# Graph attention with residual and layer norm: the softmax weighting of projected rows in 23 operations of one tile instead of five of up to six

**Profile.** The page is one execution under the profiler, slowest core; times in us unless marked ns, Lnnn a source line. Parts: engine busy times, 40 slices in busy tenths (PEclk is TensorE's granted clock), DMA queues, the critical chain, the costliest instruction groups (busy, mean ns, idle before and its releaser), DMA issues.

```text
span 1515.8 us, 23879 instructions
## 1 busy us (share of the span) xinstructions
PE 851.9 (56%) x6238; PEld 794.0 (52%) x6238; DVE 842.9 (56%) x3618; ACT 745.5 (49%) x1882; POOL 1150.8 (76%) x1185
## 2 busy tenths in 40 slices
PE   3768689769778877877888788884240000000000
PEld 3758678768778777876877787783230000000000
DVE  6058588777776875876877768855352202112100
ACT  3267466566655764765756647545044043042220
POOL 6777777777777777777777777777777777777776
PEclk9999999998998998999999979978565555555555
DMA  7266846747638558377377395532433414414211
GB/s 229 73 184 228 289 101 239 252 124 252 206 133 289 136 201 287 93 248 254 115 257 218 125 275 177 153 90 80 120 105 98 119 44 120 119 42 120 79 41 38
DMA packets 196778, 240.72 MB, mean 159 GB/s; under 512 B 70656, under 2 KB 173916, under 8 KB 192630
## 3 DMA queue, kind: packets, MB, share of 16 engines
q1 hardware_dynamic: 156865, 116.99, 26.2%
q0 software_dynamic: 37536, 71.50, 15.9%
q10 hardware_dynamic: 2277, 51.20, 8.4%
HBM read 142.61 MB, written 102.45 MB: 162 GB/s over the span
## 4 chain that ended last, share of the span: by engine, by line
DVE 20%; POOL 19%; PE 17%; ACT 12%; DMA 12%; issue 12%; SPq 7%; POOLq 1%; DVEq 0%; ACTq 0%
ACT xn L550 10%; POOL out_dram L387 8%; DMA xd<-in_x_dram,now 6%; POOL xs L368 6%; POOL xd L368 5%; SPq L294 4%; DMA xn<-z_dram 4%; DVE st L960 3%; PE hs_ps L447 3%; DVE same L860 3%; PE hs_ps L450 2%; PE sums L474 2%; PE sums L472 2%; DVE prev L870 2%; DVE zb L880 2%
## 5 line engine op out<-in xcount | busy, mean ns | idle before, releaser
L368 POOL DMA_INDIRECT xs<-in_x_dram,now x391 | 383.8, 982 | 122.4 <-issue 102.1
L368 POOL DMA_INDIRECT xd<-in_x_dram,now x391 | 384.0, 982 | 119.1 <-issue 115.8
L550 ACT ACTIVATE xn<-xn,nbias,rstd 128x128 f32<-128x128 f32 (+1 forms) x1176 | 463.8, 483 | 19.8 <-DVE nbias L679 19.8
L387 POOL DMA_INDIRECT out_dram<-xn,put_now x391 | 381.6, 976 | 119.1 <-issue 88.9
L474 PE MATMUL sums<-prev,same 128*128 128x128 f32 x782 | 176.8, 311 | 92.4 <-DVE prev L870 92.4
L870 DVE TENSOR_TENSOR prev<-sums,fac 128x128 f32<-128x128 f32 x391 | 110.6, 283 | 201.1 <-PE sums L474 182.1
L916 DVE BATCH_NORM_STATS2 st<-xn 128x6 f32<-128x128 f32 x903 | 192.1, 280 | 25.6 <-DMA xn<-z_dram 13.4
L576 ACT ACTIVATE xT<-turned 128x512 f32<-128x512 f32 x204 | 118.1, 579 | 170.9 <-PE turned L425 162.6
L474 PEld LDWEIGHTS sums<-prev,same 128*128 128x128 f32 x782 | 131.6, 211 | 111.2 <-DVE prev L870 110.5
L472 PE MATMUL sums<-hb,same 128*128 128x128 f32 x782 | 168.7, 301 | 0.1
L424 PE MATMUL turned<-ident,xs 128*128 128x128 f32 x391 | 114.9, 315 | 90.9 <-issue 75.3
(11 more groups left out here) (137 smaller groups left out, 1345.8 us busy)
## 6 DMA issues: line engine op xcount, KB each, us to landing
xn<-in_x_dram SPq DMA_DIRECT2D x15, 3264.0 KB
out_dram<-xn ACTq DMA_DIRECT2D x15, 3264.0 KB, 13.1
z_dram<-zb SPq DMA_DIRECT2D x17, 1472.0 KB
xn<-z_dram SPq DMA_DIRECT2D x25, 768.0 KB, 8.2
ef<-in_edge_attr_dram SPq DMA_DIRECT2D x16, 736.0 KB
xs<-in_x_dram,now POOLq DMA_INDIRECT x391, 2.9
xd<-in_x_dram,now POOLq DMA_INDIRECT x391, 2.8
out_dram<-xn,put_now POOLq DMA_INDIRECT x391
```

Of the source, the lines that this page charges most:

```text
L368: nc.gpsimd.indirect_dma_start(rows[par][:, t, :], None, x, bass.IndirectOffsetOnAxis(ap=now[par][:, k, t:t + 1], axis=0)).then_inc(got[pa ...
L387: nc.gpsimd.indirect_dma_start(out, bass.IndirectOffsetOnAxis(ap=put_now[par][:, t:t + 1], axis=0), xn[par][:, t, :], None, bounds_check=N ...
L550: return act.activation(row, row, ACT.Identity, scale=rstd[0:parts, r:r + 1], bias=nbias[0:parts, r:r + 1])
```

**Old kernel.**

- median of 3 runs: 1520.34 us (1515.47 to 1521.26)
- span of the profiled execution: 1515.8 us, 23879 instructions
- GpSimd (POOL) busy: 1150.8 us (76%), 1185 instructions
- VectorE (DVE) busy: 842.9 us (56%), 3618 instructions
- TensorE (PE) busy: 851.9 us (56%), 6238 instructions
- ScalarE (ACT) busy: 745.5 us (49%), 1882 instructions

**Computes.**

```python
# x (100000, 128), src/dst (50000,) sorted by dst, edge features (50000, 64); 4 heads of 32 features
h = (node_feats @ W_node).reshape(N, H, F)
e = (edge_feats @ W_edge).reshape(-1, H, F)
score = s_src[src] + s_dst[dst] + jnp.einsum('ehf,hf->eh', e, a_e)
score = jnp.where(score >= 0, score, NEG_SLOPE * score)
smax = jax.ops.segment_max(score, dst, num_segments=N)
ex = jnp.exp(score - smax[dst])
denom = jax.ops.segment_sum(ex, dst, num_segments=N)
alpha = ex / denom[dst]
msg = alpha[..., None] * h[src]
agg = jax.ops.segment_sum(msg, dst, num_segments=N)
out = agg / jnp.maximum(deg, 1.0)[:, None, None]
# and around it
x = _layernorm(x + gnn(x, ...), axis=-1)
```

**Change tried.** Each of the five pieces becomes a loop over its tiles with one `tensor_tensor` of 128 elements a partition for each tile. The places of the pieces in the softmax, the tiles in each piece, the arithmetic and the one semaphore increment after the last tile stay as they are. A group has 23 such operations instead of 5.

```diff
             def messages(par, step):
 
                 a, b = [GT * w // 16 for w in (0, 4, 5, 9, 13, 16)][step - 6:step - 4]
-                msg = hb[par][:, a:b, 0:D].rearrange("p t (h f) -> p t h f", h=H)
-                ins = dve.tensor_tensor(msg, msg, wgt[:, 0:H, a:b].rearrange("p h t -> p t h").unsqueeze(3)
-                                        .to_broadcast([P, b - a, H, F]), ALU.mult)
+                for t in range(a, b):
+                    msg = hb[par][:, t, 0:D].rearrange("p (h f) -> p h f", h=H)
+                    ins = dve.tensor_tensor(msg, msg, wgt[:, 0:H, t:t + 1].to_broadcast([P, H, F]), ALU.mult)
                 if b == GT:
                     ins.then_inc(msg_full, 1)
```

**Effect.** The kernel now needs 0.76% less time.

The changed kernel took 1507.06 us (median of 4 runs, 1504.99 to 1508.86) beside 1520.8 us of the kernel before in the same rounds; the ratio is 0.9924, 95% interval 0.9902 to 0.9946. That is faster, by 0.5% to 1.0%.

A forecast was written before the change was run, and what follows sets the result against it. The prediction took GpSimd, issuing gathers and scatters one after the other, to bound the kernel. Of 22 us of gather delay beside the pieces about 6 us would stay: 1520 - 16 = 1504 us, stated as 1505 us, range 1497 to 1523 us.

The forecast's parts named there:

- GpSimd bounds the kernel: Whole kernel: 782 gathers (768 us), 391 scatters (382 us) and 1185 gaps of 0.3 us fill nearly all of 1515.8 us.
- the reserve: Second half of a round: the z tiles a gather waits for are about ten tiles ahead of it.
- 1.2 us of VectorE time more in each group, 20 us in all, off the path: VectorE, 17 groups: 23 pieces take 4.6 us where five took about 3.4 us, without reaching the path.
- A long piece (one multiplication of the weighting over up to six tiles) holds a gather up: Gathers beside the weighting: one starting together with a piece of 640 elements takes 1.61 us instead of 0.94 us.
- 22 us of the gathers' excess stand beside the pieces: Of 33 us by which all gathers exceed 0.94 us, 1.3 us in each of 17 groups stands beside weighting pieces.
- 6 us of it stay after the split: Gathers between short pieces: at most one piece holds a gather, so about 6 us of the 22 us stay.
- The feared case: Gathers beside short pieces wait for the whole run, 1.03 us instead of 0.82 us: 1532 us; slower by over 0.5%: 0.08.
- The sum: Whole kernel: 1520 us less 16 us gives 1504 us, stated as 1505 us; faster by over 0.5%: 0.70.

**Why the prediction was right, and where one of its terms was mis-sized.**

The main cause of the measured outcome: GpSimd sets the end, and its gathers were held up, by 22.4 us in all, by the weighting's long multiplications with two SBUF inputs. The split into short ones took 9.8 us of that away (12.6 us stayed). The profiled executions of all six kernels show that the span follows GpSimd:

| kernel | GpSimd busy us | span us | span less busy |
|---|---|---|---|
| before | 1150.8 | 1515.8 | 365.0 |
| changed | 1140.8 | 1506.6 | 365.8 |
| changed, a gap between pieces | 1135.7 | 1501.0 | 365.3 |
| 23 short reductions in place of the multiplication | 1130.6 | 1496.0 | 365.4 |
| five long reductions in its place | 1129.9 | 1495.2 | 365.3 |
| no multiplication | 1130.1 | 1495.3 | 365.2 |

The span is GpSimd's busy time and 365 to 366 us in every one, while VectorE's busy time goes from 791.6 to 901.8 us.

Point by point:

- **GpSimd bounds the kernel: right.** The prediction read this from the busy times of 782 gathers and 391 scatters and gaps of 0.3 us that together fill the span. In the kernel before and after no gap is above 0.4 us. Its figure for the reserve was too high: the z tiles were 5 to 10 tiles ahead of the gathers (median 7) and not about ten, and after the change 1 to 9 (median 6).
- **1.2 us of VectorE time more in each group, 20 us in all, off the path: right.** VectorE became busier by 20.4 us, and the ends of the traces moved by what the gathers saved. With reductions of one SBUF input in place of the multiplications, 23 short ones and five long ones took 1498.11 and 1497.35 us (ratios 0.9859 and 0.9857 to the kernel before).
- **A long piece (one multiplication of the weighting over up to six tiles) holds a gather up: right, and the cause is now narrower.** A gather that started 0.03 us behind a multiplication of 640 elements took 1.61 us; one that started 0.03 us behind a reduction of 640 elements, with one SBUF input and 0.81 us long, took 0.94 us. With all five pieces as such reductions the kernel took 1497.35 us, as without any multiplication (1497.27 us), beside 1518.99 us of the kernel before. The output isn't what does it either: `match`, a comparison that writes 256 elements to SBUF in 0.41 us with one input in PSUM, has a mean excess of 0.004 us over 102 gathers, and a multiplication of 256 elements in 0.42 us has 0.354 us over 14. So it is the second SBUF input that makes a multiplication hold a gather, and the gather then waits until the multiplication has ended. The Trainium skill, SBUF — State Buffer, section "Who interferes with whom", states that an instruction of VectorE with two SBUF inputs contends with a GpSimd instruction that reads SBUF, since its second input comes through the shared read interface. The trace agrees, for the gathers read their row numbers from SBUF: 0.402 us mean excess beside the multiplications, and 0.004 us beside `match`. Not every delay in the traces has two SBUF inputs behind it: four to seven gathers a trace (nine in one) ended only 0.82 us after `s_fneg`, a short operation with a single SBUF input at the end of a chain; how much of that wait is its own wasn't tested.
- **22 us of the gathers' excess stand beside the pieces: right.** Summed over the trace it is 22.4 us. Leaving the multiplication out shortened the gathers by 20.3 us and the span by 20.5 us.
- **6 us of it stay after the split: missed, by half.** 12.6 us stayed. The step took for granted that a gather gets in between any two short pieces, from one place where it got in between short operations with two SBUF inputs (0.94 us). That place was a lucky one: in the same chain of short operations a gather took up to 1.45 us in the kernel before and 1.77 us in the changed one, held to the end of the chain. Pieces are 0.28 us long and start every 0.20 us, so they overlap, and a gather that started 0.51 us into a run of five was held until the last of them ended (1.40 us); another, started 0.15 us into a run of six, got in at once (0.95 us). The feared case, that a gather waits for the rest of the run, did occur: 20 gathers beside pieces took over 1.25 us. With a small one-input operation between the pieces the rest fell to 5.6 us, none of these gathers took over 1.18 us, and the kernel took 1501.48 us, ratio 0.988.
- **The sum.** The prediction put the saving at 16 us and said 1505 us; the median was 1507.06 us. The traces give 9.3 us from the gathers and 9.2 us in the span. The medians show more, 13.7 us, and that the time came as near as 2.1 us to the forecast is partly luck. The traced execution of the changed kernel is the slowest of its four (1508.86 us), which is 1.8 us of the difference; the interval of the ratio, 0.9902 to 0.9946, is 8 to 15 us and holds the traces' figure. What of the remaining 3 us is the change isn't settled.

Why a gather started at one moment gets in between overlapping pieces, and at another doesn't, isn't settled either; the durations show only that it hangs on the moment, and that a gap removes the long waits.

**What to carry to other kernels.**

Where GpSimd issues indirect DMAs without a pause and sets the end, look in the timeline at its operations that take longer than the median, and at what VectorE does in their first 0.2 us. Then look at the VectorE operation's inputs first, at its length second, and at gaps between short ones third. A single SBUF input freed the gathers here when it was tried; one input in PSUM was only read from other operations of the same trace. VectorE's own time may grow while GpSimd doesn't come to wait for it: compare when a buffer's last reader ended with when the next gather starts, for here the added work brought the smallest such distance from 12.9 to 4.7 us. The mean of a group hides the delays: 60 of 782 gathers carried 22.4 of the 33 us here. And a single place where a gather gets through doesn't show that the next one will; look at all gathers beside the same operations.

**What the runs showed of the hardware that was not expected.**

Short VectorE operations one behind another do not always let a gather in. In the changed kernel a gather that met a run of five two-input pieces of 0.28 us, started every 0.20 us, took 1.40 us, and one that met a run of two took 1.38 us; with a reduction of 64 elements between the pieces the most was 1.18 us. A single short operation with two SBUF inputs, among operations of other kinds, costs little: beside `z_plus`, which adds 128 elements a partition from two SBUF tensors, the mean excess was 0.041 us over 55 gathers in the kernel before, and beside the multiplications of 128 elements in the changed kernel 0.173 us over 71.

The longest wait of the changed kernel wasn't beside a multiplication. A gather that started 0.06 us behind a short comparison with two SBUF inputs, at the head of six short operations in a row, took 1.77 us, and ended 0.82 us after the last of them, one with a single SBUF input.

With the small operation between the pieces, VectorE was 59 us busier than in the kernel before (901.8 and 842.9 us), and the time was 1.2% shorter.
